# A decoder layer on one core: every engine's loop cut to one unit of two tiles, TensorE's among them

## The chip, the core and the metric

The kernel runs on one core of a Trainium2 chip. The metric is the device time of the core in microseconds (us). TensorE (PE) does the matmuls, with its weight loads beside them (PEld); VectorE is DVE, ScalarE is ACT, GpSimd is POOL, and SyncE (SP) issues all transfers.

## The reference

```python
x = x + attn(layernorm(x), W_qkv, W_out)          # 16 heads of 64, rotary q and k, causal mask
x = x + xattn(layernorm(x), ctx, ctx, Wq, ... bo)  # 16 heads of 8, keys and values from ctx
x = x + ffn(layernorm(x), weights, scale, bias)    # sign of the weights, scale, bias, clip to 100
```

x and ctx are 128 sequences of 64 positions and 128 features, all fp32. The rotation takes pairs of features: out1 = x1 cos − x2 sin, out2 = x1 sin + x2 cos.

## The kernel before, in words

**Tiles and stages.** A tile is two sequences: 128 rows. There are NT = 64 tiles, worked in pairs: `a` is the even, `b` the odd tile of a pair. The work of a tile is spread over eight stages, 0 to 7, and the kernel is a software pipeline: step s holds stage 0 of one pair, stage 1 of the pair before, and so on (`Step.tile(stage, half)`, L210). The name `b3` in a step is the odd tile at stage 3. Within a step each engine runs a list written out by hand; engines are tied together by counting semaphores alone. A wait that others make needless is left out in the loop (`if not t.looped`).

**TensorE's list** (L465 to L689), in order, with the lines of the helpers: SCORES_A (masks L409, then L421), ATTEND_B (L430), C_SCORES_A (L445), X_T_A (L491), C_OUT_A (L513), V_B (L400 to L402), X_T_B, OUT_B (L437), C_K_B, Q1 (L392 to L394), C_PROBS_T_B (L462), X2_T_B, K1, FFN_B (L563), C_V_A (L569), C_ATTEND_B (L455), X1_T_B (L579), PROBS_T_A (L462), C_Q_B (L591), SCORES_B, ATTEND_A, C_SCORES_B, C_OUT_B (L613), X2_T_A (L618), V_A, OUT_A, C_K_A, Q0, C_PROBS_T_A, FFN_A, C_V_B, K0, C_ATTEND_A, X1_T_A, PROBS_T_B, C_Q_A. Q0 and Q1 are the two halves of q of both tiles of a pair, K0 and K1 those of k.

**Loops.** ACT, DVE, POOL and SP run steps −1 to 15 and the last ones written out, and in between a loop whose body is two steps, s and s + 1 (`run`, L213 to L220). Two steps are needed because the x that feeds q, k and v and the rotated q and k have a buffer for each pair parity (`upar`, L194). TensorE has no loop: its steps are all written out (L692).

**x, split.** xnT (normalised, transposed x) is split in a high part (ACT, L814, L827) and a low part (POOL, L1112, L1146), `xnT_hi[upar]` and `xnT_lo[upar]`, two tiles side by side. `projection_t` (q and k) reads both tiles, `projection` (v) the columns of its own.

**Rotation.** DVE multiplies a half of q by the sine and cosine tables out of PSUM (`times`, L857, 1024 columns for both tiles); SP copies the sine product to `q_swap` with feature halves exchanged, in four transfers (L313 to L318); POOL adds it to the cosine product in place, one instruction of 1024 columns for both tiles (L1056, L1070, L1118, L1130). TensorE's scores read `q_cos` and `k_cos`.

**PSUM.** Three slots of two banks and two single banks; for each, a list says who holds it in turn and which semaphore frees it (`in_slot0` ... `in_bank1`, L225 to L236; `read_out`, L256). SP's list is L320 to L375, ACT's L702, DVE's L861, POOL's L1044.

Of the kernel before, what the change touches and what calls it, by code (L numbers as in the profile page):

```python
# [32 lines left out]
def decoder_layer(nc, x, ctx_t, w_q, w_k, w_v_in, w_o, c_wq, c_wk, c_wv, c_wo, c_bq, c_bk, c_bv,  # L33
# [3 lines left out]
    LAST_STEP = NT // 2 - 2 + LAST_STAGE  # L37
    LOOP_FROM, LOOP_TO = (LAST_STAGE + 2) // 2 * 2, NT // 2 - 2

    with ExitStack() as ctx:  # L40
# [3 lines left out]
        def sem(name):  # L44
            return ctx.enter_context(nc.semaphore(name))
# [38 lines left out]
        def two(name, shape, dt=F32):  # L84
# [60 lines left out]
        ctx_loaded = [sem(f"ctx_loaded{i}") for i in range(2)]  # L145
        y_stored = [sem(f"y_stored{i}") for i in range(2)]
# [36 lines left out]
        d_to_mv, g_to_clip, s_to_x, s_to_res, s_to_ctx, s_to_y = map(  # L183
            sem, ["d_to_mv", "g_to_clip", "s_to_x", "s_to_res", "s_to_ctx", "s_to_y"])
        s_to_q0, s_to_q1, s_to_k0, s_to_k1 = map(sem, ["s_to_q0", "s_to_q1", "s_to_k0", "s_to_k1"])

        class Tile:


            def __init__(self, base, off, looped=False):  # L190
# [3 lines left out]
                self.par, self.upar = whole % 2, whole // 2 % 2  # L194
# [29 lines left out]
        SCORES_A, Q1, C_ATTEND_B, SCORES_B, C_PROBS_T_A, C_ATTEND_A = range(6)  # L224
        in_slot0 = [(2, 0, d_sub), (1, 1, d_q1), (4, 1, a_coT), (2, 1, d_sub), (3, 0, a_cpT), (3, 0, a_coT)]  # L225
        ATTEND_B, V_B, C_PROBS_T_B, PROBS_T_A, ATTEND_A, V_A, Q0, PROBS_T_B = range(8)
        in_slot1 = [(3, 1, a_oT), (2, 1, a_v), (4, 1, a_cpT), (2, 0, a_pT), (2, 0, a_oT), (1, 0, a_v),
                    (0, 1, d_q0), (2, 1, a_pT)]
        C_SCORES_A, K1, C_SCORES_B, K0 = range(4)
        in_slot2 = [(3, 0, d_csub), (1, 1, d_k1), (3, 1, d_csub), (0, 1, d_k0)]  # L230
        C_OUT_A, X_T_B, C_K_B, FFN_B, X1_T_B, C_Q_B, X2_T_A, C_K_A, C_V_B = range(9)
        in_bank0 = [(4, 0, d_x2), (0, 1, a_xT), (3, 1, a_ck), (5, 1, a_f), (3, 1, a_x1T), (3, 1, a_cq),
                    (4, 0, a_x2T), (2, 0, a_ck), (3, 1, a_cv)]
        X_T_A, OUT_B, X2_T_B, C_V_A, C_OUT_B, OUT_A, FFN_A, X1_T_A, C_Q_A = range(9)
        in_bank1 = [(0, 0, a_xT), (3, 1, d_x1), (5, 1, a_x2T), (3, 0, a_cv), (4, 1, d_x2), (2, 0, d_x1),
                    (4, 0, a_f), (2, 0, a_x1T), (2, 0, a_cq)]  # L236
        c_out_psum_a = x_psum_b = c_k_psum_b = ffn_psum_b = x1_psum_b = bank[0]
        c_q_psum_b = x2_psum_a = c_k_psum_a = c_v_psum_b = bank[0]
        x_psum_a = out_psum_b = x2_psum_b = c_v_psum_a = c_out_psum_b = bank[1]
        out_psum_a = ffn_psum_a = x1_psum_a = c_q_psum_a = bank[1]  # L240
        scores_psum_a = q1_psum = c_attend_psum_b = scores_psum_b = c_probs_t_psum_a = slot[0]
        c_attend_psum_a = slot[0]
        attend_psum_b = v_psum_b = c_probs_t_psum_b = probs_t_psum_a = attend_psum_a = slot[1]
        v_psum_a = q0_psum = probs_t_psum_b = slot[1]
        c_scores_psum_a = k1_psum = c_scores_psum_b = k0_psum = slot[2]


# [953 lines left out]
```

## Time and profile before

| | us |
|---|---|
| median of 3 runs | 969.75 (966.74 to 973.99) |
| the profiled execution, its own time | 971.33 |
| its span, first to last instruction | 969.5 |
| mean granted TensorE clock | 0.987 |

Busy time is the union of an engine's instructions. Idle time before an instruction is put down to what released it; "issue" means that nothing which the profile shows was waited for. A matmul's end is modelled, and matmuls overlap: the distance between two starts tells more of TensorE than the busy time. q1 carries the kernel's own transfers; the instruction packets of TensorE are on q8, those of the others on q14.

### The profile page before, as it was taken

The numbers are of one execution on the slowest core, as the hardware profiler recorded it, in microseconds if no ns is written. First come the engines' busy times: TensorE is split into PE (matmuls) and PEld (weight loads), VectorE is DVE, ScalarE is ACT, GpSimd is POOL, SyncE is SP. The second block draws the span as 40 slices with busy tenths as digits, with TensorE's granted clock in tenths as the row PEclk, the third lists the DMA queues.
The fourth block names the chain that finished last, engine by engine and source line by source line (L and its number), as shares of the span: only waits on it lengthen the run. The fifth ranks groups of instructions, "written<-read, shape, count | busy, mean of one in ns | idle before, by whom it ended". The sixth has DMA issues, their size and how long they took to land.

```text
span 969.5 us, 43851 instructions
## 1 busy us (share of the span) xinstructions
PE 907.3 (94%) x18386; PEld 805.1 (83%) x18386; DVE 854.6 (88%) x1291; ACT 650.6 (67%) x1350; POOL 807.8 (83%) x968
## 2 busy tenths in 40 slices
PE   5689999999999999999999999999999999999984
PEld 2678888898899898889889888988888888888763
DVE  2789999899999899989999899999999999999852
ACT  2256676677777677667677676777777677776773
POOL 1678888898989898888898898988899898988764
PEclk9899999999999999999999999999999999999996
DMA  4544334434433443343344343444334344433200
GB/s 126 132 113 102 85 86 107 97 89 96 106 86 89 106 107 83 92 97 88 90 104 99 77 106 81 94 106 105 89 88 100 88 92 106 111 80 82 65 17 15
DMA packets 64515, 89.26 MB, mean 92 GB/s; under 512 B 13536, under 2 KB 47456, under 8 KB 64352
## 3 DMA queue, kind: packets, MB, share of 16 engines
q1 hardware_dynamic: 64352, 86.73, 39.0%
q8 instruction: 146, 2.39, 1.1%
q14 instruction: 17, 0.14, 0.0%
HBM read 15.37 MB, written 4.19 MB: 20 GB/s over the span
## 4 chain that ended last, share of the span: by engine, by line
PE 88%; DVE 3%; issue 3%; POOL 2%; ACT 2%; SPq 1%; DMA 1%; POOLq 0%; DVEq 0%
PE slot L462 11%; PE bank L437 11%; PE slot L430 7%; PE slot L445 7%; PE slot L421 6%; PE slot L392 6%; PE slot L393 6%; PE slot L394 6%; PE slot L455 5%; PE slot L400 3%; PE slot L402 3%; PE slot L401 3%; PE slot L409 2%; PE bank L613 1%; PE bank L563 1%
## 5 line engine op out<-in xcount | busy, mean ns | idle before, releaser
L392 PE MATMUL slot<-xnT_hi,w_hi 128*128 128x256 f32 x512 | 156.5, 306 | 7.7 <-POOL xnT_lo L1146 5.1
L393 PE MATMUL slot<-xnT_lo,w_hi 128*128 128x256 f32 x512 | 145.9, 285 | 0.0
L394 PE MATMUL slot<-xnT_hi,w_lo 128*128 128x256 f32 x512 | 145.8, 285 | 0.0
L437 PEld LDWEIGHTS bank<-wo,oT 128*128 128x128 f32 x1024 | 121.8, 192 | 6.0 <-DVE x L917 0.5
L437 PE MATMUL bank<-wo,oT 128*128 128x128 f32 x1024 | 124.8, 275 | 0.3 <-DVE x L917 0.3
L1042 POOL TENSOR_TENSOR rstd<-veps,neg_half 128x1 f32<-128x1 f32 x192 | 105.2, 548 | 15.0
L392 PEld LDWEIGHTS slot<-xnT_hi,w_hi 128*128 128x128 f32 x512 | 99.0, 193 | 9.7 <-issue 6.5
L393 PEld LDWEIGHTS slot<-xnT_lo,w_hi 128*128 128x128 f32 x512 | 99.4, 194 | 0.0
L394 PEld LDWEIGHTS slot<-xnT_hi,w_lo 128*128 128x128 f32 x512 | 98.8, 193 | 0.0
L430 PE MATMUL slot<-pT,v 64*64 64x64 f32 x4096 | 79.4, 219 | 18.0 <-issue 16.9
L858 DVE TENSOR_TENSOR q_sin<-slot,rope_s 128x1024 f32<-128x1024 f32 x64 | 78.0, 1219 | 15.5 <-PE slot L394 15.5
L430 PEld LDWEIGHTS slot<-pT,v 64*64 64x64 f32 x4096 | 70.3, 135 | 22.0 <-issue 21.6
L1062 POOL TENSOR_TENSOR probs<-exps,pinv 128x1024 f32<-128x1024 f32 x32 | 61.0, 1905 | 25.2 <-DVE pinv L948 24.7
L1040 POOL TENSOR_TENSOR veps<-mv,eps 128x1 f32<-128x1 f32 x192 | 36.5, 190 | 54.5 <-DVE mv L874 34.0
L1118 POOL TENSOR_TENSOR q_cos<-q_cos,q_swap 128x1024 f32<-128x1024 f32 x32 | 75.9, 2371 | 4.7 <-DMA q_swap<-q_sin 4.7
L1056 POOL TENSOR_TENSOR q_cos<-q_cos,q_swap 128x1024 f32<-128x1024 f32 x32 | 75.9, 2373 | 2.5 <-DMA q_swap<-q_sin 2.5
L858 DVE TENSOR_TENSOR k_cos<-slot,rope_c 128x1024 f32<-128x1024 f32 x64 | 77.8, 1216 | 0.0
L858 DVE TENSOR_TENSOR q_cos<-slot,rope_c 128x1024 f32<-128x1024 f32 x64 | 77.8, 1215 | 0.0
L858 DVE TENSOR_TENSOR k_sin<-slot,rope_s 128x1024 f32<-128x1024 f32 x64 | 77.6, 1213 | 0.1
L445 PE MATMUL slot<-ck_j,cqT 32*64 32x256 f32 x1024 | 73.6, 388 | 4.3 <-issue 3.7
L1070 POOL TENSOR_TENSOR k_cos<-k_cos,k_swap 128x1024 f32<-128x1024 f32 x32 | 76.9, 2403 | 0.6 <-DMA k_swap<-k_sin 0.6
L1130 POOL TENSOR_TENSOR k_cos<-k_cos,k_swap 128x1024 f32<-128x1024 f32 x32 | 76.1, 2379 | 0.7 <-DMA k_swap<-k_sin 0.7
(162 smaller groups left out, 2791.4 us busy)
## 6 DMA issues: line engine op xcount, KB each, us to landing
q_swap<-q_sin SPq DMA_DIRECT2D x256, 128.0 KB, 2.4
k_swap<-k_sin SPq DMA_DIRECT2D x256, 128.0 KB, 2.5
x_in<-in_x SPq DMA_DIRECT2D x64, 64.0 KB, 2.0
x_res<-in_x SPq DMA_DIRECT2D x64, 64.0 KB, 2.8
ctxT<-in_ctx_t SPq DMA_DIRECT2D x64, 64.0 KB, 2.2
out_y<-y SPq DMA_DIRECT2D x64, 64.0 KB, 1.8
probs<-in_w_q SPq DMA_DIRECT2D x1, 512.0 KB, 4.2
probs<-in_w_k SPq DMA_DIRECT2D x1, 512.0 KB, 3.9
```

Source lines behind the costliest of these rows:

```text
L392: mm(cols, hi, hi_x[:], start=True, stop=False)
L393: mm(cols, hi, lo_x[:], start=False, stop=False)
L394: last = mm(cols, lo, hi_x[:], start=False, stop=True)
L430: last = mm(psum[seq(par), col:col + SEQ], v[t.par][seq(b), head * HD:(head + 1) * HD], pT[t.par][seq(b), par * (PAIRS // 2) + pair // 2, ...
L437: last = mm(psum[:, 0:D], oT[t.par][:, pair, :], wo[:, pair, :], start=pair == 0, stop=pair == PAIRS - 1)
L445: last = mm(to.rearrange("p (j b k) -> p j b k", b=NB, k=SEQ)[:, :, b, :], cqT[t.par][quad(g), seq(b)], ck_j[t.par][quad(g), :, seq(b)], s ...
L462: last = transpose(to, squares_of, ident[:])
L858: return tt(by_head(dst[:], SEQ), by_head(psum[:], SEQ), table[:].unsqueeze(1).broadcast_to([P, H, SEQ]), ALU.mult)
L1042: tt(rstd[k][t.par][:], veps[k][t.par][:], neg_half[:], ALU.pow).then_inc(g_rstd[k], 1)
L1056: tt(q_cos[1][b2.upar][:], q_cos[1][b2.upar][:], q_swap[1][:], ALU.add).then_inc(g_q1, 2)
L1070: tt(k_cos[1][b2.upar][:], k_cos[1][b2.upar][:], k_swap[1][:], ALU.add).then_inc(g_k1, 2)
L1130: tt(k_cos[0][b1.upar][:], k_cos[0][b1.upar][:], k_swap[0][:], ALU.add).then_inc(g_k0, 2)
```

## The change

**TensorE loops too, and every loop has one step as its body.** `run` takes the number of steps ahead of the loop: 5 for TensorE, 6 for ACT, DVE and POOL, 7 for SP. TensorE now takes the values of its waits from registers in the loop, as the others do.

```diff
-        def run(eng, body):
-            for s in range(-1, LOOP_FROM):
+        def run(eng, body, last):
+
+            for s in range(-1, last):
                 body(Step(2 * s))
-            with eng.Fori(2 * LOOP_FROM, 2 * LOOP_TO - 1, 4) as s:
+            with eng.Fori(2 * last, NT - 3, 2) as s:
                 body(Step(s, 0, True))
-                body(Step(s, 2, True))
-            for s in range(LOOP_TO, LAST_STEP + 1):
+            for s in range(NT // 2 - 1, NT // 2 - 1 + last):
                 body(Step(2 * s))
...
-            for s in range(-1, LAST_STEP + 1):
-                step(Step(2 * s, 0, LOOP_FROM <= s < LOOP_TO))
+            run(pe, step, 5)
```

**Single buffers.** The split x has one buffer, the rotated q and k one each, apart from the cosine products; what is in them for tile a and for tile b is freed tile by tile. v's part of x is copied by a transfer to `xv`, one buffer for each tile of the pair.

```diff
-        xnT_hi = two("xnT_hi", [P, 2 * P], F32R)
-        xnT_lo = two("xnT_lo", [P, 2 * P], F32R)
-
+        xnT_split = sb("xnT_split", [P, 2, 2 * P], F32R)
+        xnT_hi, xnT_lo = xnT_split[:, 0, :], xnT_split[:, 1, :]
+        xv = two("xv", [P, 2, P], F32R)
...
-        q_cos = [two(f"q_cos{i}_", [P, F]) for i in range(2)]
-        k_cos = [two(f"k_cos{i}_", [P, F]) for i in range(2)]
+        q_cos, q_rot, k_cos, k_rot = (two(n, [P, F]) for n in ("q_cos", "q_rot", "k_cos", "k_rot"))
...
+                if a2.exists():
+                    sp.sem_inc(s_to_xv)
+                    sp.dma_start(xv[a2.par][:].bitcast(F32), xnT_split[:, :, own(a2)].bitcast(F32)).then_inc(x_moved[a2.par], 16)
...
-                hi_x, lo_x = xnT_hi[t.upar][:, own(t)], xnT_lo[t.upar][:, own(t)]
+                hi_x, lo_x = xv[t.par][:, 0, :], xv[t.par][:, 1, :]
```

**The rotation's sum, per tile.** Four sums of 1024 columns per step become eight of 512, in runs of 128.

```diff
+            def of(a, t):
+
+                return a[:].rearrange("p (i t c) -> p i t c", t=2, c=P)[:, :, t.par, :]
...
-                    tt(q_cos[1][b2.upar][:], q_cos[1][b2.upar][:], q_swap[1][:], ALU.add).then_inc(g_q1, 2)
...
+                    tt(of(q_rot[1], a2), of(q_cos[1], a2), of(q_swap[1], a2), ALU.add).then_inc(g_q1, 1)
```

New waits: DVE's `q_cos` and `k_cos` products wait for POOL's sums of the pair before (`g_q1`, `g_k0`), ACT's and POOL's parts of x for `x_moved` and POOL's also for `t_k1`, SP's swaps of k0 and q1 for `g_k0` and `g_q1`, and SP's `xv` of tile b for `t_v`.

**New lists.** All five lists and the holders of the PSUM slots are in a new order. TensorE's: X2_T_A, K0, X1_T_A, C_ATTEND_A, SCORES_A, FFN_A, C_Q_A, PROBS_T_B, C_K_B, C_SCORES_A, ATTEND_B, X2_T_B, Q1, OUT_B, C_V_A, C_PROBS_T_B, V_B, C_OUT_A, FFN_B, K1, X_T_A, X1_T_B, C_ATTEND_B, SCORES_B, X_T_B, C_Q_B, PROBS_T_A, C_V_B, C_SCORES_B, ATTEND_A, C_OUT_B, V_A, OUT_A, C_PROBS_T_A, Q0, C_K_A. Slot 0 is held by SCORES_A, Q1, SCORES_B, V_A and Q0 in turn, slot 1 by C_ATTEND_A, PROBS_T_B, ATTEND_B, V_B, C_ATTEND_B, PROBS_T_A and ATTEND_A, slot 2 by K0, C_SCORES_A, C_PROBS_T_B, K1, C_SCORES_B and C_PROBS_T_A. The arithmetic and the number of matmuls are the same. DVE's list runs, from OUT_A on: x1 of a4, the reciprocal of b4, statistics and aggregates, the sum of b5's exponentials, then q_sin and q_cos of Q0, k_sin and k_cos of K0.

## Rows read from the trace of the kernel before

**Rows 1.** the page, busy us and share of the span, with instructions (x)

```profile
PE 907.3 (94%) x18386; PEld 805.1 (83%) x18386; DVE 854.6 (88%) x1291; ACT 650.6 (67%) x1350; POOL 807.8 (83%) x968
```

**Rows 2.** waits of PE, 150 to 880 us: total us, times, longest us

```profile
PE slot L430 <- issue: 15.6, 21, 1.3
...
PE bank L618 <- issue: 0.2, 1, 0.2
```

**Rows 3.** instructions of line L491 from 149.9 us on

```profile
L491 PE MATMUL bank<-ident,xn x26: 327/328/330, 149.9 to 861.3; 128*128 128x128 f32 x26
```

**Rows 4.** timeline of PE, masks L409: start us, us, what it is

```profile
204.97 0.41 PE L409 MATMUL slot<-mask_bf,ident_bf 64*64 64x512 bf16 x4
...
218.64 0.41 PE L409 MATMUL slot<-mask_bf,ident_bf 64*64 64x512 bf16 x4
...
246.33 0.41 PE L409 MATMUL slot<-mask_bf,ident_bf 64*64 64x512 bf16 x4
...
259.82 0.41 PE L409 MATMUL slot<-mask_bf,ident_bf 64*64 64x512 bf16 x4
```

**Rows 5.** the page, DMA queues: packets, MB, share of 16 engines

```profile
q8 instruction: 146, 2.39, 1.1%
q14 instruction: 17, 0.14, 0.0%
```

**Rows 6.** timeline of PE, 587 to 592 us

```profile
587.19 1.04 PE L462 MATMUL slot<-ident,probs 128*128 128x128 f32 x8
588.06 0.39 PE L591 MATMUL bank<-x1nT,cwq 128*128 128x128 f32 x2
588.38 0.41 PE L409 MATMUL slot<-mask_bf,ident_bf 64*64 64x512 bf16 x4
588.62 1.10 PE L421 MATMUL slot<-k_cos,q_cos 64*64 64x64 f32 x64
589.55 0.98 PE L430 MATMUL slot<-pT,v 64*64 64x64 f32 x50
591.87 0.34 PE L430 MATMUL slot<-pT,v 64*64 64x64 f32 x8 [1.35 <-issue]
```

**Rows 7.** DMA queues, 265 to 880 us

```profile
q8 instruction: 98, 1.61, 1.2%
```

**Rows 8.** timeline of PE, 512.9 to 517.6 us

```profile
513.50 0.36 PE L392 MATMUL slot<-xnT_hi,w_hi 128*128 128x256 f32 x1
...
515.11 0.86 PE L455 MATMUL slot<-cpT,cv_m 64*32 64x64 f32 x64
```

**Rows 9.** timeline of DVE, 495.5 to 497.5 us

```profile
496.71 0.28 DVE L1031 TENSOR_TENSOR x<-bank,x_res 128x128 f32<-128x128 f32 x1
497.02 0.29 DVE L866 BATCH_NORM_STATS2 stats<-x 128x6 f32<-128x128 f32 x1
```

**Rows 10.** windows 205:860 and 900:969: busy us by engine, clock, DMA share, GB/s

```profile
205.00:860.00 655.00, 637.38 (x13324) 572.59 (x13327) 610.92 (x924) 465.08 (x970) 581.20 (x696) 1.00 0.42 95
900.00:969.00 69.00, 51.46 (x1116) 41.78 (x1108) 37.12 (x67) 40.61 (x88) 42.52 (x66) 0.90 0.10 25
```

**Rows 11.** groups by form: busy us, mean ns of one, idle before

```profile
L858 DVE TENSOR_TENSOR q_sin<-slot,rope_s 128x1024 f32<-128x1024 f32 x64 | 78.0, 1219 | 15.5 <-PE slot L394 15.5
...
L1070 POOL TENSOR_TENSOR k_cos<-k_cos,k_swap 128x1024 f32<-128x1024 f32 x32 | 76.9, 2403 | 0.6 <-DMA k_swap<-k_sin 0.6
...
L1112 POOL TENSOR_TENSOR xnT_lo<-xnT,xnT_hi 128x128 fp32r<-128x128 f32 x32 | 14.7, 459 | 6.4 <-ACT xnT_hi L814 6.4
```

**Rows 12.** timeline of all engines, 500 to 530 us

```profile
503.10 1.10 PE L421 MATMUL slot<-k_cos,q_cos 64*64 64x64 f32 x64
...
504.28 1.23 DVE L906 TENSOR_REDUCE pmax<-slot 128x16 f32<-128x1024 f32 x1 [0.25 <-PE slot L421]
...
513.03 1.22 DVE L858 TENSOR_TENSOR q_sin<-slot,rope_s 128x1024 f32<-128x1024 f32 x1
...
514.17 1.22 DVE L858 TENSOR_TENSOR q_cos<-slot,rope_c 128x1024 f32<-128x1024 f32 x1
```

More of the change, by code:

```diff
@@ L220, in run @@
                 body(Step(2 * s))
[L224 to L236, printed above, removed]
@@ L244, in decoder_layer @@
-        v_psum_a = q0_psum = probs_t_psum_b = slot[1]
-        c_scores_psum_a = k1_psum = c_scores_psum_b = k0_psum = slot[2]
+        SCORES_A, Q1, SCORES_B, V_A, Q0 = range(5)
+        in_slot0 = [(2, 0, d_sub), (1, 1, d_q1), (2, 1, d_sub), (1, 0, a_v), (0, 1, d_q0)]
+        C_ATTEND_A, PROBS_T_B, ATTEND_B, V_B, C_ATTEND_B, PROBS_T_A, ATTEND_A = range(7)
+        in_slot1 = [(4, 0, a_coT), (3, 1, a_pT), (3, 1, a_oT), (2, 1, a_v), (4, 1, a_coT), (2, 0, a_pT),
+                    (2, 0, a_oT)]
@@ new lines, in decoder_layer @@
+        K0, C_SCORES_A, C_PROBS_T_B, K1, C_SCORES_B, C_PROBS_T_A = range(6)
+        in_slot2 = [(1, 1, d_k0), (3, 0, d_csub), (4, 1, a_cpT), (1, 1, d_k1), (3, 1, d_csub), (3, 0, a_cpT)]
+        FFN_A, C_K_B, OUT_B, C_OUT_A, X1_T_B, X_T_B, C_V_B, C_OUT_B, OUT_A, C_K_A = range(10)
+        in_bank0 = [(5, 0, a_f), (3, 1, a_ck), (3, 1, d_x1), (4, 0, d_x2), (3, 1, a_x1T), (0, 1, a_xT),
+                    (3, 1, a_cv), (4, 1, d_x2), (2, 0, d_x1), (2, 0, a_ck)]
+        X2_T_A, X1_T_A, C_Q_A, X2_T_B, C_V_A, FFN_B, X_T_A, C_Q_B = range(8)
@@ new lines, in step @@
+                if b5.exists():
+                    dve.wait_ge(a_cexp, b5.n + 1)
+                    reduce(csum[b5.par][:], cexps[b5.par][:], AX_X, ALU.add).then_inc(d_csum, 1)
+                if b2.exists():
+                    dve.wait_ge(t_q0, b2.n + 1)
+                    if not b2.exists(2):
+                        dve.wait_ge(rope_ready, 1)
+                    times(q_sin[0], q0_psum, rope_s).then_inc(d_q0sin, 2)
+                if b2.exists():
+                    if not b2.looped:
+                        if b2.exists(2):
+                            dve.wait_ge(g_q0, b2.through - 2)
+                    if not b2.exists(2):
+                        dve.wait_ge(rope_ready, 1)
+                    times(q_cos[0], q0_psum, rope_c).then_inc(d_q0, 2)
@@ L864, in step @@
+                if b2.exists():
+                    if not b2.looped:
+                        dve.wait_ge(t_q1, b2.n + 1)
+                    if not b2.exists(2):
+                        dve.wait_ge(rope_ready, 1)
+                    times(q_sin[1], q1_psum, rope_s).then_inc(d_q1sin, 2)
                 if b4.exists():
@@ L1033, in _ @@
-            run(dve, step)
+            run(dve, step, 6)
         @block.gpsimd
@@ new lines, in step @@
+                if a1.exists():
+                    pool.wait_ge(a_xT, a1.n + 1)
+                    if a1.exists(2):
+                        pool.wait_ge(x_moved[a1.par], a1.landed - 16)
+                    if not a1.looped:
+                        if a1.exists(2):
+                            pool.wait_ge(t_q1, a1.through - 2)
+                    if a1.exists(2):
+                        pool.wait_ge(t_k1, a1.through - 2)
+                    tt(xnT_lo[:, own(a1)], xnT[a1.par][:], xnT_hi[:, own(a1)].bitcast(F32),
+                       ALU.subtract).then_inc(g_xlo, 1)
@@ L1153, in _ @@
             nc.gpsimd.memset(cv_m[1][:], 0.0).then_inc(pool_setup, 1)
-            run(pool, step)
+            run(pool, step, 6)
 def _constants():
```

1093 lines of the change are left out of this document (551 added, 542 removed).

## The prediction

> **What bounds the kernel now.** I read the page first: TensorE is busy for 94% of the span, VectorE 88%, GpSimd 83% [rows 1]. Three engines near the bound say little, so the next view is who TensorE waits for in the steady stretch, 150 to 880 us. Four lines answer, and all four say "issue" (the largest and the smallest in [rows 2]): for 730 us TensorE waits for no other engine. It waits only in the runs of small matmuls (attention L430 15.6 us, cross scores and scores the rest) and 0.2 us elsewhere, at most 1.3 us at a time.
>
> How long is a step? The transpose L491 runs once per step; 26 of them start from 149.9 to 861.3 us [rows 3], so 25 steps take 711.4 us, 28.45 us each. How long without "issue" stalls? The masks L409 open each half of a step. One first half with no stall takes 204.97 to 218.64, 13.67 us; a second half 246.33 to 259.82, 13.49 us [rows 4]. Together 27.16 us: the floor of TensorE's own work. Each step loses 28.45 − 27.16 = 1.29 us. The idle row shows less, because a matmul's end is drawn some 0.25 us after the next could start.
>
> What is that "issue"? Instruction fetch. q8 brings 146 instruction packets, 2.39 MB [rows 5]: 16.4 KB each, and TensorE has 2 x 18,386 = 36,772 instructions [rows 1], so a packet holds 256 of 64 bytes. In the stall at 591.87 the matmuls before it are 50 + 64 + 4 + 2 + 8 = 128 with as many loads [rows 6]: just one packet back to 587.19. TensorE's loop is written out in full, so it streams a new packet every 256 instructions; big matmuls use one up slowly, the small ones here in 4.7 us including 1.35 us idle. Stalls come where a packet ends within a run of small matmuls.
>
> The other four engines run in loops. They share q14, 17 packets in the whole run [rows 5], and between 265 and 880 us the view of DMA queues has no q14 line at all, while q8 has 98 packets [rows 7]. I read it so: a loop body that stays in the instruction memory is not fetched again.
>
> **The change part by part.**
>
> *TensorE loops.* Its loop covers 26 of 37 steps (one iteration per step, s = 5 to 30). A body is 36,772 / 32 = 1,149 instructions plus waits, about 1,190, or 4.7 packets. If it stays resident, the 26 iterations fetch nothing and save 26 x 1.29 = 33.5 us. The step must be one unit of two tiles for that; two units would be 9 packets. The unrolled head and tail keep their stalls.
>
> The back edge and the register sums for the waits fall to TensorE's sequencer. The body ends with Q0's twelve matmuls and begins, one transpose later, with K0's twelve, K0 alone filling 513.50 to 515.11, 1.6 us [rows 8]: some 3 us of queued work over it. VectorE's loop closes after L1031; there 0.31 us pass from L1031 to the next iteration's L866, a 0.28 us step, with no idle shown [rows 9]. I count zero; if the cover failed it would cost up to 0.3 us x 26 = 8 us, if the body is resident.
>
> *Can the others keep a 27.16 us step?* From 205 to 860 us VectorE is busy 610.9 of 655 us and GpSimd 581.2 [rows 10]; times 28.45 / 655 that is 26.5 and 25.2 us per step. VectorE's work is unchanged: 0.6 us left. GpSimd gives up four sums of 1024 columns (2.40 us, [rows 11]) for eight of 512. With 0.46 us for 128 columns [rows 11] the line gives 0.46 + 384 x (2.40 − 0.46) / 896 = 1.29 us, so 8 x 1.29 − 4 x 2.40 = +0.7 us: 25.9 us, 1.2 us left. The strided view inside is not in the trace; I take it at no extra.
>
> *Single buffers and the new order.* The tightest handover I find is Q0 → q_sin, q_cos → SCORES_A, which share slot 0. A matmul of such a row ends 0.28 us after its start [rows 8]; 0.08 us pass to VectorE (504.20 to 504.28), q_sin takes 1.14 us to q_cos [rows 12], q_cos 1.22 [rows 11], and some 0.08 back: SCORES_A may start 2.8 us after Q0's last matmul. TensorE has meanwhile K0 (1.6) and C_ATTEND_A (0.8) [rows 8] and three small steps, C_K_A, X2_T_A and X1_T_A, some 0.15 each: also 2.8 us. It fits with nothing over. VectorE reaches q_sin just then: after OUT_A it has six small steps (0.1 to 0.3 us, as [rows 9]) and one sum of 1.1, some 2.2 us, while OUT_A ended 2.4 us before Q0. The rotated single buffers are split by tile, and scores of a tile end some 20 us before its sums rewrite it. xnT's copies follow K1 by a transpose, 10 us ahead of Q0.
>
> *v's copy.* Two more DMAs per step of 128 KB, beside sixteen swaps of the same size; DMA is 42% busy [rows 10]. They are issued several us ahead of V_B, and V_A's more. If they were late, V waits; I count zero, at worst 0.5 us per step (13 us).
>
> For all of this I take half of what VectorE has left, 0.3 us per step, 26 x 0.3 = +8 us; the ends are 0 and 1.29 us (the whole gain).
>
> *Fill and drain.* X_T_A moves from the head of the step to beyond its middle, some 15 us later, and the last feed-forward product FFN_B by some 5 us (estimates, from adding up the groups of rows 4, 6 and 8 in the two orders). So the pipeline is about 10 us shallower. But in the 69 us from 900 on TensorE is busy 51.5 [rows 10]: most of the drain is work, not waiting. I take −4 us, with ends −10 and +6.
>
> *Sum.* 969.5 − 33.5 + 8 − 4 = 940.0 us of span. The profiled run took 971.3 us, 1.8 more than its span and 1.6 more than the median of 969.75; so 940 + 1.8 − 1.6 = 940 us.
>
> **A rule that speaks against it.** The Trainium skill, "Runtime: NRT & Kernel Launch", section "Instruction fetch mechanics", says the instruction memory is only two lines, that prefetch is sequential, and that a taken branch outside the current two pages forces a fetch before execution goes on. The same section gives TensorE 128 KiB. By the two-line rule the body of 4.7 packets is fetched anew each time and the branch stalls, which is rival 1. No row here shows a loop of more than one or two packets, so the trace can't refute it for TensorE.
>
> **The rivals.**
>
> 1. *The body doesn't stay (slower).* What the trace shows is small bodies only; the fetches of q8 keep one packet ahead, no more. Then the page stalls stay and each back edge waits for a packet. A packet was had in at most 4.7 us [rows 6]; with 2.5 of it under the queued matmuls above, 2.2 us x 26 = +57 us: 970 + 57 − 4 = 1023 us. From 0.5 us exposed per back edge the kernel is slower by 1%. For it: the stalls themselves; a memory that ran several packets ahead would not run dry within 250 instructions. Against: resident loops refetch nothing [rows 7], and q14's last packet before 265 us means each engine kept what its loop touched.
>
> 2. *VectorE or a handover takes the place of the stall.* VectorE runs out of its 0.6 us, and TensorE waits 0.9 us per step ahead of the scores: 1.29 − 0.9 leaves 26 x 0.4 = 10 us, 970 − 10 − 4 = 956 us. For it: VectorE's q_sin waits for TensorE for 15.5 us of the run [rows 11], in the very handover above. Against: TensorE waits for none of them now, even in halves without stalls [rows 2, 4].
>
> 3. *Nothing comes of it.* The new order and buffers cost what the fetches did: 968 us. Against: same as 2.
>
> **How the numbers follow.** Forecast 0.63 (own range 928 to 951), rival 2 0.14, rival 3 0.08, rival 1 0.15. The measurement tells about 1% (9.7 us). Faster by more: 0.63 and most of rival 2, 0.75; slower: rival 1, 0.15; between: 0.10. The range reaches from 928, all handovers free and the drain shorter, to 972, so that it holds rivals 2 and 3 but not 1; 0.17 is left out.
>
> **What would show it.** Right: q8 has some 55 to 60 packets, none in the loop; TensorE's "issue" waits vanish there; the step is 27.2 to 27.7 us; GpSimd's sums take 1.3 us. If q8 still shows over 140 packets and a stall follows each back edge, rival 1 holds. If TensorE waits for VectorE ahead of L421, rival 2. A step below 27.1 would refute the floor, a changed drain of more than 10 us my last term.

## The result, and the profile after

| | before | after |
|---|---|---|
| median, us (14 runs each) | 972.25 (966.74 to 974.50) | 964.65 (961.16 to 966.37) |
| ratio of the runs | | 0.992, 95% interval 0.9903 to 0.9937 |
| profiled execution, its own time / span | 971.33 / 969.5 | 964.84 / 963.1 |

The change makes the kernel faster by 0.8%, 7.6 us. The forecast was 940 us, 3% faster. One run of experiment 2, at 1075.93 us, was in a slower state of the chip and is left out. The range of 928 to 972 us holds the result; the step of 1% that most of the chance lay on was not reached. On another chip, later, the same kernel had a ratio of 0.985 (below).

The page after, busy time and DMA queues (packets, MB, share), beside [rows 1, 5]:

```profile
PE 913.3 (95%) x18386; PEld 811.6 (84%) x18386; DVE 847.5 (88%) x1291; ACT 651.3 (68%) x1350; POOL 822.2 (85%) x1096
...
q8 instruction: 32, 0.52, 0.2%
q14 instruction: 13, 0.11, 0.0%
```

TensorE fetches 32 packets instead of 146, and none from 265 to 850 us: its body of 4.7 packets stays. What TensorE waits for from 150 to 880 us, beside [rows 2] (total us, times, longest):

```profile
PE slot L421 <- DVE q_cos L875: 1.5, 2, 0.9
PE bank L702 <- DVE x L963: 0.6, 1, 0.6
PE slot L433 <- issue: 0.5, 1, 0.5
```

The "issue" waits are gone, and this view puts nothing in their place: 2.6 us in 730. (It leaves out idle time under 0.15 us, and it draws a matmul's end late; a short wait that it misses is found below.) Now the period, from X_T_A, which is L596 after ([rows 3] before), and from the masks of two halves ([rows 4] before):

```profile
L596 PE MATMUL bank<-ident,xn x26: 273/273/273, 164.8 to 857.8; 128*128 128x128 f32 x26
```

```profile
333.70 0.41 PE L421 MATMUL slot<-mask_bf,ident_bf 64*64 64x512 bf16 x4
...
347.36 0.41 PE L421 MATMUL slot<-mask_bf,ident_bf 64*64 64x512 bf16 x4
```

25 steps take 693.0 us instead of 711.4; the steps from 194 us on take 27.64 us, each the same to 0.01 us. A half is 13.66 us (333.70 to 347.36) and the other the rest, 13.98. So the shortest step is now 27.64 us, not the 27.16 that the halves of [rows 4] gave (the first of the 25 steps takes 29.6).

Not all of the 27.64 us is TensorE's own work. From the timeline, 345 to 348 us:

```profile
345.91 1.22 DVE L875 TENSOR_TENSOR q_cos<-slot,rope_c 128x1024 f32<-128x1024 f32 x1
...
347.33 0.14 PEld L421 LDWEIGHTS slot<-mask_bf,ident_bf 64*64 64x64 bf16 x4 [0.19 <-issue]
347.36 0.41 PE L421 MATMUL slot<-mask_bf,ident_bf 64*64 64x512 bf16 x4
```

The masks of SCORES_A start 0.24 us after VectorE's q_cos has ended, in each of the 20 steps from 300 to 850 us (0.237 to 0.239). In experiment 8, where the trace names this wait (0.8 us), they start 0.24 us after it too. The last matmul of C_ATTEND stands 0.27 us ahead of the masks here and 0.15 in half B, where no wait stands between. So TensorE waits 0.12 us a step for VectorE. That leaves 27.52 us.

Split at the seventh and the last X_T_A, the spans show where the time went:

| | before | after | difference |
|---|---|---|---|
| start to the seventh X_T_A | 149.9 | 164.8 | +14.9 |
| 25 steps | 711.4 | 693.0 | −18.4 |
| last X_T_A to the end | 108.2 | 105.3 | −2.9 |

The loop gives 18.4 us, and fill and drain together take 12.0 us back. Windows of the loop and of the drain after (columns as [rows 10]):

```profile
205.00:855.00 650.00, 648.71 (x13499) 584.79 (x13498) 615.63 (x936) 474.53 (x991) 602.13 (x799) 1.00 0.45 104
900.00:963.00 63.00, 42.85 (x862) 34.86 (x854) 28.73 (x52) 33.36 (x71) 34.89 (x59) 0.85 0.06 15
```

TensorE is busy nearly all through the loop (648.7 of 650 us), VectorE 26.2 and GpSimd 25.6 us of each 27.64. In the last 63 us TensorE is now idle for 32% of the time; in the last 69 us before the change it was 25% [rows 10]. The per-tile sums, beside [rows 11]:

```profile
L1174 POOL TENSOR_TENSOR q_rot<-q_cos,q_swap 128x512 f32<-128x512 f32 x32 | 41.5, 1296 | 0.0
...
L1135 POOL TENSOR_TENSOR k_rot<-k_cos,k_swap 128x512 f32<-128x512 f32 x32 | 41.0, 1282 | 1.6 <-DMA k_swap<-k_sin 1.6
```

They take 1.28 to 1.30 us in the strided view; 1.29 was forecast.

**Where the fill loses.** The second step shows most of it. It lasts 24.4 us after and 16.7 before, for 10.3 against 8.9 us of matmuls (an estimate: the groups of the step by their spacing in the loop). The two windows, the one before first:

```profile
26.80:43.50 16.70, 10.75 (x127) 9.69 (x127) 11.95 (x15) 2.19 (x6) 11.71 (x10) 0.90 0.67 149
```

```profile
31.20:55.60 24.40, 15.31 (x132) 13.52 (x131) 14.69 (x17) 4.55 (x9) 14.73 (x16) 0.72 0.54 123
```

And the chain in the timeline after (start us, us, engine, line, idle before):

```profile
34.75 0.27 ACT L768 COPY xnT<-bank 128x128 f32<-128x128 f32 x1 [2.76 <-DMA xv<-xnT_split]
...
35.07 1.03 ACT L801 COPY v<-slot 128x1024 f32<-128x1024 f32 x1
...
36.15 0.38 PE L404 MATMUL slot<-xnT_split,w_hi 128*128 128x256 f32 x1 [2.33 <-ACT v L801]
...
44.39 0.64 PE L421 MATMUL slot<-mask_bf,ident_bf 64*64 64x512 bf16 x4 [3.62 <-POOL q_rot L1174]
...
49.34 0.58 PE L404 MATMUL slot<-xnT_split,w_hi 128*128 128x256 f32 x1 [2.60 <-DVE exps L1027]
```

Q0 waits 2.33 us because V_A holds slot 0 and ScalarE's copy of v stands behind its wait for v's transfer. SCORES_A waits 3.62 us for GpSimd's last rotated part. Q1 waits 2.60 us until VectorE has read the scores out of the same slot 0. The X_T of the next pair stands behind all three in TensorE's list. The granted clock is 0.72 in this step (0.90 before), so that part of its matmuls runs at the lower level, 1.2 GHz: the masks at 44.39 take 0.64 us, where they take 0.41 in the loop. Of the 7.7 us by which the step is longer, 1.4 are more matmuls and 3.1 more idle time (24.40 − 15.31 against 16.70 − 10.75). The other 3.2 are matmuls that take longer: TensorE is busy for 5.0 us more than the 10.3 of its work, and before for 1.85 more than 8.9.

### The profile page after: what moved, and what is told of

It reads as the page before. It is cut to its first block, busy times and chain, and to the rows that moved or that the text cites. A ratio compares the mean times of both kernels' runs of the same rounds, so it can differ in the third digit from the quotient of the medians.

```text
span 963.1 us, 45046 instructions
## 1 busy us (share of the span) xinstructions
PE 913.3 (95%) x18386; PEld 811.6 (84%) x18386; DVE 847.5 (88%) x1291; ACT 651.3 (68%) x1350; POOL 822.2 (85%) x1096
## 3 DMA queue, kind: packets, MB, share of 16 engines
q1 hardware_dynamic: 81760, 95.12, 42.3%
## 4 chain that ended last, share of the span: by engine, by line
PE 87%; SPq 5%; DVE 2%; issue 2%; ACT 2%; DMA 1%; POOL 0%; POOLq 0%; DVEq 0%
PE bank L449 11%; PE slot L474 11%; PE slot L442 7%; PE slot L457 6%; PE slot L433 6%; PE slot L404 6%; PE slot L405 6%; PE slot L406 6%; PE slot L467 5%; PE slot L412 3%; PE slot L414 3%; PE slot L413 3%; PE slot L421 2%; SPq L316 2%; PE bank L515 1%
## 5 line engine op out<-in xcount | busy, mean ns | idle before, releaser
L404 PE MATMUL slot<-xnT_split,w_hi 128*128 128x256 f32 x512 | 156.9, 306 | 7.1 <-DVE exps L1027 2.6
L406 PE MATMUL slot<-xnT_split,w_lo 128*128 128x256 f32 x512 | 146.5, 286 | 0.0
L405 PE MATMUL slot<-xnT_split,w_hi 128*128 128x256 f32 x512 | 146.3, 286 | 0.0
L404 PEld LDWEIGHTS slot<-xnT_split,w_hi 128*128 128x128 f32 x512 | 101.2, 198 | 9.3 <-DVE exps L1027 2.8
L405 PEld LDWEIGHTS slot<-xnT_split,w_hi 128*128 128x128 f32 x512 | 99.8, 195 | 0.1
L406 PEld LDWEIGHTS slot<-xnT_split,w_lo 128*128 128x128 f32 x512 | 99.2, 194 | 0.0
L442 PEld LDWEIGHTS slot<-pT,v 64*64 64x64 f32 x4096 | 66.9, 134 | 25.6 <-issue 25.6
L433 PEld LDWEIGHTS slot<-k_rot,q_rot 64*64 64x64 f32 x4096 | 73.0, 136 | 8.0 <-issue 4.2
L433 PE MATMUL slot<-k_rot,q_rot 64*64 64x64 f32 x4096 | 72.8, 219 | 3.6 <-issue 3.6
L442 PE MATMUL slot<-pT,v 64*64 64x64 f32 x4096 | 74.5, 221 | 1.2 <-ACT pT L782 1.2
L457 PE MATMUL slot<-ck_j,cqT 32*64 32x256 f32 x1024 | 69.9, 387 | 0.3 <-ACT cqT L779 0.3
L474 PE MATMUL slot<-ident,cprobs 128*128 128x128 f32 x512 | 67.7, 276 | 2.2 <-DVE cexps L950 2.2
L474 PE MATMUL slot<-ident,probs 128*128 128x128 f32 x512 | 66.5, 273 | 0.4 <-issue 0.4
```

What stands on the lines that cost most here:

```text
L404: mm(cols, hi, xnT_hi, start=True, stop=False)
L405: mm(cols, hi, xnT_lo, start=False, stop=False)
L406: last = mm(cols, lo, xnT_hi, start=False, stop=True)
L433: last = mm(psum[seq(half), col:col + SEQ], q[seq(par), at:at + SEQ], k[seq(par), at:at + SEQ], start=False, stop=True, skip_group_check=True)
L442: last = mm(psum[seq(par), col:col + SEQ], v[t.par][seq(b), head * HD:(head + 1) * HD], pT[t.par][seq(b), par * (PAIRS // 2) + pair // 2, ...
L457: last = mm(to.rearrange("p (j b k) -> p j b k", b=NB, k=SEQ)[:, :, b, :], cqT[t.par][quad(g), seq(b)], ck_j[t.par][quad(g), :, seq(b)], s ...
```

## The experiments

The theory after the result had three parts. The packets alone made the stalls, and the loop removes them. The new order costs 0.5 us a step of TensorE's own time, by more changes of tile shape. The new order and the single buffers lengthen the fill.

**1. TensorE's steps written out again** (order, buffers and the other loops as changed).

```diff
-            run(pe, step, 5)
+            for s in range(-1, NT // 2 + 4):
+                step(Step(2 * s, 0, 5 <= s < NT // 2 - 1))
```

> The changed kernel with TensorE's 26 looped steps written out again; the order, the buffers and the loops of the other engines stay. Theory A (the 1.29 us stalls of before came from TensorE's instructions arriving in packets, and the loop alone took them away): queue q8 goes back to about 146 packets from 32, a stall of about 1.3 us a step returns, the step goes from 27.64 to 28.7 to 28.9 us, and the time rises by 26 x 1.0 to 1.3 = 26 to 34 us, to 990 to 998 us, slower than before the change by 2 to 3%; the first six steps keep their 160 us. Theory B (the loop of TensorE gave little, since the stalls only took up time in which TensorE would have waited for others): under 8 us is lost, 965 to 972 us. The difference between this run and before the change (972.25) is then what the new order and buffers cost by themselves: 18 to 26 us under A, nothing under B.

Measured: 989.27 us (985.05 to 989.62), ratio to before 1.0156 (1.0104 to 1.0208). q8 has 146 packets, the mean step is 28.80 us (720.0 us for 25). Theory A holds: the packets are back and the step lies in its range, the time just below it (990 to 998). The loop is worth 989.27 − 964.65 = 24.6 us, and the new order and buffers alone would have made the kernel 17.0 us slower. But the stalls do not sit where they did. Waits of TensorE and of VectorE, 265 to 850 us:

```profile
PE slot L421 <- DVE q_cos L876: 15.3, 17, 1.0
PE slot L433 <- issue: 2.3, 3, 1.4
```

```profile
DVE x L964 <- DMA x_res<-in_x: 31.4, 17, 2.6
```

Only a part is TensorE's own missing packet. In 17 of 20 steps VectorE waits for the residual's transfer x_res, comes late to q_cos, and TensorE waits for it ahead of SCORES_A. The timeline of one such step:

```profile
490.05 1.61 SPq L336 DMA_DIRECT2D x_res<-in_x  x1
...
493.11 0.29 DVE L964 TENSOR_TENSOR x<-bank,x_res 128x128 f32<-128x128 f32 x1 [2.24 <-DMA x_res<-in_x]
...
496.21 1.21 DVE L876 TENSOR_TENSOR q_cos<-slot,rope_c 128x1024 f32<-128x1024 f32 x1
...
497.57 0.41 PE L421 MATMUL slot<-mask_bf,ident_bf 64*64 64x512 bf16 x4 [1.01 <-DVE q_cos L876]
```

SyncE's issue of x_res took 1.61 us here and 0.33 in the changed kernel. That is so in 3 of the 20 steps. In most of the others it is the swaps ahead of x_res in SyncE's list that took over 1 us, so that x_res was issued up to 2.5 us later in the step than in the changed kernel (7.5 us after X_T_A there). Of 532 issues from 265 to 850 us, 69 took over 1 us, and each of the 69 has a packet of q8 in flight; they end 0.30 to 0.37 us after the packet has landed (10th to 90th percentile). Before the change it was 51 of 492, each of them with a packet; in the changed kernel, without packets, none of 552. So an instruction packet of TensorE also holds up SyncE's queue by about 1 us.

**2. Two steps in the body of TensorE's loop; 3. TensorE looping in the kernel before.**

```diff
-            run(pe, step, 5)
+            for s in range(-1, 5):
+                step(Step(2 * s))
+            with pe.Fori(10, NT - 3, 4) as s:
+                step(Step(s, 0, True))
+                step(Step(s, 2, True))
+            for s in range(NT // 2 - 1, NT // 2 + 4):
+                step(Step(2 * s))
```

> The changed kernel with a body of TensorE's loop that holds two steps instead of one (about 2,370 instructions, 9.3 packets of 256, in place of 4.7). If the memory for instructions takes a body of this size: q8 stays near 37 packets, the step at 27.6 us, the time within 2 us of 964.65 (the 13 back edges saved are 13 x 0.2 = 3 us at most). If it doesn't (rival 1 of the prediction, one size further up): q8 shows 32 + 13 x 9 = about 150 packets, and each taken branch pays a fetch, so 13 x 1.3 to 2.6 us = 17 to 34 us more with the stalls inside the body on top, 985 to 1020 us.

```diff
-            for s in range(-1, LAST_STEP + 1):
-                step(Step(2 * s, 0, LOOP_FROM <= s < LOOP_TO))
+            run(pe, step)
```

> The kernel before with one thing changed: TensorE's steps loop over two tile pairs' worth of work as the other engines' do, and nothing of the order, the buffers or POOL's sums is touched. Theory A (the stalls are packets alone, and the new order is what costs 0.5 us a step and the longer fill): the stalls of before go if the body stays in memory, the step falls from 28.45 to 27.1 to 27.3 us and the fill keeps its 145 us, so 972 - 26 x 1.15 to 1.3 = 938 to 942 us, about 25 us faster than the changed kernel. Theory B (the new order and buffers are needed for the gain): 960 to 972 us. If the larger body doesn't stay in memory, q8 shows over 140 packets and the time is 985 us or more.

Measured: 1058.45 us (1053.34 to 1063.57, three runs), ratio 1.0908 (1.0836 to 1.0980), and 1029.68 us (1026.63 to 1033.91), ratio 1.0596 (1.0537 to 1.0656). In the first the body didn't stay, and it cost more than expected (985 to 1020 us and about 150 packets). In the second the last sentence applied (985 us or more), so that it can't tell theory A from B. Page and waits, 265 to 850 us, of the two-step body:

```profile
q8 instruction: 169, 2.77, 1.2%
```

```profile
PE bank L484 <- issue: 30.7, 10, 3.7
PE slot L433 <- issue: 15.8, 10, 2.5
```

and of the kernel before with the loop:

```profile
q8 instruction: 165, 2.70, 1.2%
```

```profile
PE slot L409 <- issue: 29.7, 9, 3.8
PE slot L430 <- issue: 14.2, 18, 1.9
```

L484 and L409 are the first matmuls of the two bodies. A body of over 9 packets is fetched anew in each iteration, and its first packet costs a stall of up to 3.8 us. Rival 1's mechanism is real for larger bodies; a back edge costs (1058.45 − 964.65) / 13 = 7.2 us with the stalls that come back inside the body. It also says what the rest of the change is for: the loop of the kernel before needs two steps, since its buffers alternate by pair, and that body does not stay.

**4 and 5. How large a body stays.** Semaphore instructions pad the one-step body: 128, then 64, behind each of Q0, Q1, K0 and K1.

```diff
+            def pad(n):
+                for _ in range(n):
+                    pe.sem_inc(t_pad)
...
                     projection_t(k0_psum, 1, 0).then_inc(t_k0, 2)
+                    if b1.looped:
+                        pad(128)
```

> The changed kernel with 512 semaphore instructions more in the body of TensorE's loop, 128 behind each of Q0, Q1, K0 and K1: about 1,700 instructions, 6.6 packets, between the 4.7 of the change and the 9.3 that did not stay. It asks only how large a body stays in memory. If 8 packets (128 KB) are the bound, q8 still shows 32 to 36 packets and nothing in the loop, and the time grows by what the semaphore instructions themselves take. If the bound lies between 4.7 and 6.6 packets, q8 shows some 32 + 26 x 6.6 = 200 packets, and steps begin with a stall of 2 to 4 us for the first packet.

> The padded body again with half the semaphore instructions, 256. In the run with 512 the fetches per iteration were 227 / 26 = 8.7 packets, where 1,176 + 512 instructions are only 6.6: each semaphore instruction takes two places, and that body had about 2,210. This one has about 1,700, 6.6 packets. If 8 packets (128 KB) are the bound, q8 shows 32 to 36 packets and none in the loop; if the bound is below 6.6, q8 shows some 32 + 26 x 6.6 = 205. The time itself grows by the semaphore instructions, 26 x 256 x 0.165 = 1,100 us, in either case.

Measured: 3167.19 us with 512, 1930.90 us with 256. The pages:

```profile
q8 instruction: 259, 4.24, 0.6%
```

```profile
q8 instruction: 33, 0.54, 0.1%
```

The body with 256 stays, the one with 512 does not. How large are they? The 256 instructions brought one packet more than the changed kernel has (33 against 32), so that each takes one place of 64 bytes, not the two that were expected. The bodies then are about 1,190 + 256 and 1,190 + 512 instructions, 5.6 and 6.6 packets. The packets in the trace bear it out. Ahead of the loop and behind it all three kernels fetch 15 and 12; the first iteration fetches 5 in the changed kernel, 6 with 256 and 7 with 512. With 512 each of the other 25 iterations fetches 9, and 15 + 7 + 25 x 9 + 12 = 259. DMA queues with 512, 500 to 2500 us, 17.8 iterations:

```profile
q8 instruction: 159, 2.61, 0.5%
```

(The division 227 / 26 = 8.7, from which the two places were read, takes packets fetched for packets of the body. The body of 9.2 packets in experiment 2 fetches 11 an iteration in the same way, more than it holds.)

So the limit lies between bodies of 5.6 and 6.6 packets, by the packets in use between 7 (the 6 fetched and the one in which the loop begins) and 9. The Trainium skill, "Runtime: NRT & Kernel Launch", section "Instruction fetch mechanics", gives TensorE's instruction memory as 128 KiB: at 16 KiB a packet that is 8, between the two. The same section's rule of two lines, on which rival 1 was built, is contradicted by the bodies of 4.7 and 5.6 packets that stay.

The time of both is mostly that of the semaphore instructions: (64.86 − 27.64) / 256 = 0.145 us each, where 0.165 was expected. Slower matmuls are in this figure, since the granted clock was 0.78 in this run.

**6. SCORES_A directly ahead of ATTEND_B.** Half A's order becomes C_ATTEND_A, FFN_A, C_Q_A, PROBS_T_B, C_K_B, SCORES_A, ATTEND_B, C_SCORES_A.

```diff
-                    scores(scores_psum_a, a2).then_inc(t_s, 1)
...
                     mm(c_k_psum_b[:, 0:P], cwk[:], ctxT[b3.par][:], start=True, stop=True).then_inc(t_ck, 1)
+                if a2.exists():
...
+                    scores(scores_psum_a, a2).then_inc(t_s, 1)
                 if b3.exists():
```

> The changed kernel with one move in TensorE's half A: SCORES_A goes from behind PROBS_T_B to directly ahead of ATTEND_B, and C_SCORES_A behind ATTEND_B, so that runs of matmuls with the same tile shape stand together as before the change. Theory A (the 0.5 us a step by which the matmuls' own time rose are the changes of tile shape between small groups, 0.15 to 0.3 us each): the step falls from 27.64 to 27.3 to 27.45 us, 26 x 0.2 to 0.3 = 5 to 8 us, to 957 to 960 us. Rival (the later SCORES_A delays VectorE's row maxima and with them the next wait of Q1 for slot 0): a new wait of TensorE for VectorE of 0.3 us a step or more appears, and the time is the same as or above 964 us.

Measured: 986.33 us (985.42 to 989.68), ratio 1.0137 (1.0090 to 1.0184); the step is 28.43 us. The rival decided the time. The small groups of half A (C_ATTEND, masks, SCORES, C_SCORES, ATTEND, from each group's start to the next one's) take 4.10 us in place of 4.32. Of these 0.22 us, 0.18 are masks, SCORES, ATTEND and C_SCORES with other neighbours (3.40 to 3.23), just below what theory A had (0.2 to 0.3). But Q1 starts 0.64 us later behind its predecessor, and C_Q_A's spacing grows from 0.22 to 0.50: PROBS_T_B behind it now starts 0.055 us after GpSimd's probs has ended, in each of 19 steps, where it had 1.04 us to spare. All that the waits name for the matmuls, 265 to 850 us:

```profile
PE slot L404 <- DVE exps L1027: 8.4, 21, 0.4
```

**7 and 8. SCORES ahead of C_ATTEND, in half B, then in both halves.**

```diff
                 if b2.exists():
...
                     scores(scores_psum_b, b2).then_inc(t_s, 1)
+                if b4.exists():
...
+                    cross_attend(c_attend_psum_b, b4).then_inc(t_co, 1)
```

> The changed kernel with one exchange in TensorE's half B: SCORES_B stands ahead of C_ATTEND_B instead of behind it, so that the small groups no longer change shape from 64x32 to 64x64. Theory A (the change of tile shape between C_ATTEND and the masks costs TensorE about 0.1 us a half, and C_ATTEND followed by a 128x128 group costs nothing, as in the kernel before): the step falls from 27.64 by 0.05 to 0.15 us, 1 to 4 us in all, 961 to 963 us, and the groups C_ATTEND, masks and SCORES together take 0.1 us less. Rival: nothing is gained or the scores wait for POOL's or VectorE's part of the rotation, 964 us or more.

> The exchange of the run before in half A too: SCORES_A stands 0.8 us sooner behind Q0, with which it shares slot 0. This tests the handover of which the prediction said that it fits with nothing over. If that holds, TensorE waits ahead of the masks for VectorE's q_cos by 0.5 to 0.9 us in every step, the step grows to 28.0 to 28.4 us and the time is 974 to 985 us. If the handover has slack after all, the step falls by another 0.1 us and the time is 960 us.

Measured: 966.08 us (965.09 to 969.58), ratio 0.9944 (0.9925 to 0.9964), step 27.83 us; and 999.21 us (997.13 to 1001.77), ratio 1.0280 (1.0252 to 1.0309), step 28.73 us. In half B theory A fell: the three groups take 2.06 us in either order, and C_Q_B and PROBS_T_A behind them take 0.19 us more, the whole of what the step grew by. That is a wait for ScalarE, which must read C_ATTEND_B out of slot 1 before PROBS_T_A may start. C_ATTEND_B comes later now, and PROBS_T_A starts 0.05 us after the reading has ended, in each of 19 steps, where it was 1.19 us in the changed kernel:

```profile
329.92 0.37 ACT L761 ACTIVATE coT<-slot,cbv 128x128 f32<-128x128 f32 x1 [1.46 <-PE slot L467]
330.34 0.85 PEld L474 LDWEIGHTS slot<-ident,probs 128*128 128x128 f32 x8 [0.16 <-ACT coT L761]
```

So the change of shape between C_ATTEND and the masks has no price. C_ATTEND takes 0.79 us in half B and 0.91 in half A of the changed kernel, and the 0.12 are the wait for q_cos found above. In half A the handover is as tight as the prediction said. Waits of the second run, 265 to 850 us:

```profile
PE slot L421 <- DVE q_cos L875: 17.7, 21, 0.8
```

SCORES_A stands 0.8 us sooner and waits 0.8 us, in every step. The time lies 14 us above the range that was expected, and the step of 28.73 us above its 28.0 to 28.4. By the spacings, the masks start 0.91 us later behind X1_T_A, and C_ATTEND_A gives back its 0.12; half B's 0.19 of the run before and 0.11 in C_Q_A and PROBS_T_B make up the rest of the 1.09 us a step.

**9. Two matmuls less in each V_A.** The product of the high part of x with the low part of the weights is left out for even tiles.

```diff
-                    mm(cols, hi_x, lo, start=False, stop=False)
+                    if t.par:
+                        mm(cols, hi_x, lo, start=False, stop=False)
```

> The changed kernel with two matmuls less in each V_A (the product of the high part of x with the low part of the weights is left out for the even tiles): 0.49 us of TensorE's work less in a step, and nothing less on any other engine. Theory A (in the loop TensorE's own work sets the period, and the other engines could keep 27.16 us): the step falls by the whole 0.49 to 27.15 us, 32 x 0.49 = 16 us in all, 949 us. Rival (the other engines and the handovers hold the period near where it is, so that a floor of 27.16 us would not have been reached anyway): the step falls by 0.2 us or less and TensorE shows waits for VectorE or ScalarE, 957 us or more.

Measured: 954.66 us (953.32 to 956.08), ratio 0.9814 (0.9791 to 0.9837), step 27.29 us. The result lies between the two expectations, nearer theory A: 0.35 us a step of the 0.49, and 954.66 us where 949 was expected. V_A's group shrinks by 0.43 us (1.47 to 1.04), and OUT_A behind it takes 0.08 more. OUT_A now starts 0.14 us after ScalarE's oT has ended, in each of 20 steps (0.58 in the changed kernel), so that ScalarE holds back the rest, by a wait too short for the view. TensorE's own work sets most of the period of the changed kernel, and the other engines can keep a period of 27.29 us; whether they could keep the 27.16 of the prediction no run tested.

**10 and 11. Half the tiles,** `NT = x.shape[0] // P // 2` in the changed kernel and in the one before; the second half of the output is left out.

> The changed kernel with half the tiles (32 instead of 64; the second half of the output is left out): 10 steps in TensorE's loop instead of 26, the same fill and drain. From 964.65 us less 16 steps of 27.64 us the theory gives 522.4 us. If fill and drain depended on the length of the run, it would be off by more than 3 us.

> The kernel before with half the tiles, in the same way. From 972.25 us less 16 steps of 28.46 us the theory gives 516.9 us, 5.5 us less than the changed kernel at this length: there the change is a loss, since its fixed part (fill and drain) is larger by some 11 to 12 us after the work that merely moved, and only 26 looped steps in place of 10 earn it back. Rival (the fixed parts are equal, and the difference of 7.6 us is all that the steps gave): the half-length kernels differ by less than 3 us, the changed one ahead.

Measured: 520.86 us (518.46 to 522.12) and 520.75 us (518.65 to 522.25); the kernel before at full length was 975.04 us on the same chip at that time. The first expectation, 522.4 us, was met. Of the second neither line was met in its number: the changed kernel is level, where it should be behind by 5.5 us, or ahead by 2.9 if the fixed parts were equal (10 of 26 steps' gain). With four runs a side, spread over 3.7 us, the times alone hardly tell this from the latter. The traces do: from the start to the seventh X_T_A and from the last one to the end the changed kernel loses 14.2 − 6.5 = 7.7 us (151.0 to 165.2, 111.0 to 104.5), and nine steps give 5.7 back. So the gain is made step by step against a fixed cost. With a gain of 7.6 us for 32 pairs and −0.1 for 16, a pair is worth 7.7 / 16 = 0.48 us, and the fixed part costs 32 x 0.48 − 7.6 = 7.8 us. But the 7.6 us are from another chip; with the 15.3 us of experiment 14 the same sum gives 0.96 and 15.5 us. The profiles at full length give 0.74 us for a step and 12 us for the fixed part. The accounts agree in sign and order, not closer.

**12 to 14. The fill: a second buffer, v read directly, and the base again.** The second pair gets its own split x (12); then v of the first two pairs reads the split x without a transfer (13); the changed kernel itself runs on the same chip as 13 (14).

```diff
+        def direct(t):
+            return not t.looped and t.n < 4
+
+        def split_x(t):
+            return xnT_second if not t.looped and t.n in (2, 3) else xnT_split
...
+                    if direct(a2):
+                        sp.sem_inc(x_moved[a2.par], 16)
```

> The changed kernel in which the second tile pair alone has a buffer of its own for the split x, as it had before the change; every other pair, the lists and the loops stay. It asks what the single buffer and v's transfer cost the fill. Theory A (in the second step ScalarE waits 2.8 us for v's transfer before it may overwrite the split x, behind it stands the copy of v, and behind that Q0, which waits 2.3 us for slot 0): Q0 of the second pair starts 1 to 2.5 us sooner, and the second step falls by as much, to 962 to 964 us; the waits ahead of SCORES_A and Q1 (3.6 and 2.6 us), which come from the new order, stay. Rival (the single buffer is the main cause of the longer fill): the fill up to the seventh pair falls by 6 us or more, and the time to 958 us or less.

> The changed kernel with the first two tile pairs handled as before the change: the second pair has its own buffer for the split x, and v of both pairs reads the split x directly, so that SyncE issues no copy for v in the fill. In the second step SyncE issues transfers without a pause from 26.4 to 39.4 us, and two of them are v's copies, 0.8 us each with their gaps, ahead of the swap of k1 on which SCORES_A waits 3.6 us. Theory A (v's transfers and the single buffer are the larger part of the longer fill): SCORES_A of the first pair starts 1.5 us or more sooner after the transpose X_T_A than in the run with the second buffer alone, the seventh X_T_A comes at 155 to 158 us instead of 161 to 165, and the time is 958 to 961 us. Rival (the new order of the lists is the larger part; SCORES_A, Q1 and Q0 share slot 0 and wait for one another whatever SyncE does): the seventh X_T_A stays at 160 us or more, and the time within 2 us of that with the second buffer alone.

> The changed kernel again, as the base on this chip: 962 to 967 us, ratio to the kernel before 0.990 to 0.994.

| | us | ratio to before | X_T_A of the second pair to SCORES_A | seventh X_T_A |
|---|---|---|---|---|
| changed (first profile) | 964.65 | 0.992 | 31.2 to 44.4 | 164.8 |
| 12, second buffer | 963.15 (961.48 to 964.13) | 0.9881 (0.9860 to 0.9901) | 29.1 to 40.7 | 161.5 |
| 13, and v direct | 962.30 (961.02 to 963.87) | 0.9849 (0.9825 to 0.9874) | 32.3 to 42.3 | 161.8 |
| 14, changed again | 962.72 (961.64 to 965.10) | 0.9854 (0.9828 to 0.9881) | 29.9 to 42.1 | 161.5 |

In 12, Q0 behind the second pair's X_T_A starts 4.0 us after it in place of 4.9, 0.9 us sooner where 1 to 2.5 were expected. SCORES_A does come 1.6 us sooner in 13 than in 12 (10.0 against 11.6 us after X_T_A), as theory A had it, and nothing comes of it at the seventh X_T_A or in the time. The waits that remain in the second step of 13, 27 to 53 us:

```profile
PE slot L436 <- POOL q_rot L1194: 3.6, 1, 3.6
PE slot L418 <- DVE exps L1047: 2.6, 1, 2.6
PE slot L418 <- DVE q_cos L895: 1.8, 1, 1.8
PE slot L418 <- POOL xnT_second L1171: 1.2, 1, 1.2
```

The rival held: the single buffer of the split x and v's transfer are not what lengthens the fill. That leaves the new order, and the single buffers of the rotated q and k with their waits; which of them does it, and which entry of the lists, was not tried, so that the cause of the longer fill is argued and not shown. The base moved as well: between two executions of one and the same kernel the seventh X_T_A came at 164.8 and at 161.5 us, so of the 14.9 us in the table above 3 may be chance. And the kernel before took 978.02 us on the last chip against 972.25 on the first, the changed one 962.72 against 964.65. The gain is 0.8% on one and 1.5% on the other, with intervals that do not meet; why the kernel before differs so much more between chips stays open. Neither 12 nor 13 beats the changed kernel by more than the measurement can tell.

## Why the prediction was wrong, step by step

- **What bounds the kernel now: right.** TensorE's stalls were its missing instruction packets. They went with the loop, and came back when it was written out.
- **The stall term, −33.5 us: right in mechanism.** In the new order the loop is worth 24.6 us by the two times and 25 x (28.80 − 27.72) = 27.0 us by the traces. In the old order it could not be measured alone (experiment 3). There the small groups take 9.28 us of a mean step against 8.02 without stalls, 1.26 us, so that the 1.29 is a fair size for what the packets cost the kernel before. What it missed is that a packet holds up SyncE's issues too.
- **The floor of TensorE's own work, 27.16 us: the first step that failed.** It was read off the order before and carried into the new one, as "the number of matmuls is the same". Measured: 27.64 us. The small groups take 8.51 us of a step in place of 8.02, by the spacing of group starts, and everything else 19.1 in either. Of the 0.49 us, 0.12 are the wait of SCORES_A for VectorE's q_cos. The rest lies alike in both halves: masks and SCORES take 1.27 us in place of 1.17, ATTEND 1.09 in place of 1.03, C_SCORES 1.04 in place of 1.02, each with another neighbour behind it than before. That the neighbour is the cause is shown for half A, where the old neighbours brought the old spacings back (experiment 6); for half B it is argued from the same spacings.
- **Waits for the others, +8 us: too large.** They are 2.6 us in 730 by the view, and 26 x 0.12 = 3 us ahead of SCORES_A that it leaves out. The handover of which the prediction said that it "fits with nothing over" is short by that much: from Q0's last matmul to the masks it takes 2.98 us (344.38 to 347.36) where 2.8 was added up, since q_cos is handed back in 0.24 us and not 0.08, and TensorE has 2.86 us of work meanwhile. At 0.8 us less work the wait grows by 0.8 (experiment 8). The floor's 25 x 0.48 = 12 us and the 8 us that were not needed offset one another in part: −25.5 us was forecast for the loop in all, −18.4 measured.
- **Fill and drain, −4 us: the second step that failed, and the larger.** Measured +12.0 in the profiles, 7.7 in those of the half lengths. The rows of the drain were read for how much of it is work. No row of the fill was read at all, and the fill took the larger part of the loss: three waits in the second step, ahead of the next X_T in TensorE's list, and a lower clock with them. Counting pipeline depth by when X_T_A comes in the step said nothing of whether its neighbours are ready when the pipeline is empty. What the prediction called a shallower pipeline is real: about 8 us of matmuls come before the seventh X_T_A that came after it before (116.6 against 108.4 us, an estimate summed from the groups). So of the fill's 14.9 us about 8 only moved there, and about 7 are new waiting and slower matmuls. Of the 8 us that left the drain, 2.9 were saved; TensorE idles more there, and about 5 were not. Together that is the 12.0.
- **The sum:** 7.1 us in the loop and 16.0 us in fill and drain make the 23.1 us between the forecast span of 940 and the measured 963.1.
- **Rival 1** was false: a body of 4.7 packets stays. Its mechanism shows at 6.6 packets and more, and at 9.2 packets at a price of 7.2 us per back edge instead of its 2.2. **Rival 2** occurred in small: 0.12 us a step in the handover that it named, where it had 0.9. **Rival 3**, 968 us, came nearest, though not for its reason alone: the stalls went, and the order gave back a part in the loop and another in the fill.
- **What would show it:** the packets in the loop (none), the sums (1.3 us) and the step (27.2 to 27.7 us) were as told. The 55 to 60 packets were 32, since the eleven steps outside the loop are partial and hold six steps' work, not eleven.

## What to carry to other kernels

A floor belongs to an order: before a reordered loop is priced, sum the new list from rows in which each group has the neighbour that it will have. A gain per step is set against a fixed part that must be read from the first steps as closely as the loop is, since there every wait is bare; here half the run length had no gain left. A handover between two engines that is added up to "just fits" is also looked for in the timeline, as a constant distance from the producer's end to the consumer's start: short waits stand in no list of waits. And where TensorE's program is written out, count its packets: with a body that stays (5.6 packets did, 6.6 did not) the stalls go, and a body that doesn't (9.2 packets) cost more than no loop.

## What the runs showed of the hardware that was not expected

- An instruction packet for TensorE delays SyncE: an issue that meets one takes about 1.5 us (median of 69) in place of 0.3 to 0.6 us, and ends some 0.37 us after the packet lands. It reached VectorE through a transfer of 64 KB that stood behind delayed ones in SyncE's list.
- The first packet of a body that does not stay costs up to 3.8 us at the back edge; in straight code the longest was 1.4 us (experiment 1; 1.3 in [rows 2]).
- A loop body of TensorE that doesn't stay fetches more packets than it holds: 9 for one of 6.6, 11 for one of 9.2.
- 256 and 512 semaphore instructions in TensorE's loop lengthened the step by 0.145 and 0.166 us each (slower matmuls, and with 512 the fetches, are in it), and each takes one place of 64 bytes.
- How soon TensorE goes on behind another engine differs by the place: 0.05 us after the producer's end for PROBS_T behind probs or coT, 0.14 for ATTEND behind pT, 0.24 for the masks behind q_cos, and 0.15 for these when TensorE was written out (experiment 1).
- SCORES takes 0.10 us less ahead of ATTEND than ahead of a 128x128 group, ATTEND 0.06 less ahead of C_SCORES (experiment 6).
